# Layer 0 attention: query latent's weights first and by halves, routing table over two steps, two pairs' output weights split in the last batch

## The diff under test

- Start: the slabs of the query latent's weights are loaded first (the context after three slabs), their high parts made by ScalarE after the first deviation, their low parts by GpSimd, into the space of the context's parts. The product is made for the first 400 tokens between the transposes of the later batches, and for the other 400 after them. The first pair's weights get their high parts earlier.
- Routing table: `early_places` moves into the first pair, `early_hits` (split off from `early_tables`) into the second; the matmuls stand behind the second pair, and what follows them comes at the end of the second pair on VectorE and is awaited in the third.
- Output: in the last batch ScalarE makes the high parts of two pairs' slabs instead of one, the first pair's fused weights are made in it, in PSUM banks 2 and 3, and split in it, with that pair's two heads.

```diff
     # sync: order of loads
+        for n in range(3):
+            slab(n)
         sp.dma_start(self.ctx_raw[:, :, :], c.a["ctx"][0, :, :, :]).then_inc(self.s("ctx_landed"), 16)
-        for n in range(self.FIRST):
-            slab(n)
...
+        slab(3)
     # pool
-        pool.wait_ge(self.s("ctx_landed"), 16)
-        pool.tensor_copy(self.ctx_hi[:, :, :], self.ctx_raw[:, :, :]).then_inc(self.s("ctx_hi"), 1)
-        self.context_low(pool, 0)
-        for n, place in ((0, self.KVC), (1, self.KR)):
+        for n in range(2):
+            pool.wait_ge(self.s("w_hi"), n + 1)
+            pool.tensor_tensor(self.dq_lo[:, n, :], self.w_raw[:, n, :], self.dq_hi[:, n, :], ALU.subtract).then_inc(
+                self.s("w_split"), 1)
+        for n, place in ((2, self.KVC), (3, self.KR)):
             self.slab_landed(pool, n)
...
+            if isinstance(j, int) and j == 0:
+                pool.wait_ge(self.s("ctx_landed"), 16)
+                pool.wait_ge(self.s("qc_units"), 2)
+                pool.tensor_copy(self.ctx_hi[:, :, :], self.ctx_raw[:, :, :]).then_inc(self.s("ctx_hi"), 1)
+                self.context_low(pool, 0)
     # pe
-        for b in range(B):
-            self.norm.back(pe, b)
-        wait_for_input(c, pe, self)
-        pe.wait_ge(self.s("w_split"), self.FIRST)
+        def query_latent(m, h):
+            pe.wait_ge(self.s("w_split"), m + 1)
+            self.norm.wait_low(pe, 4 * h + 4)
...
+        half_back(self.norm, pe, 0)
+        for m in range(2):
+            query_latent(m, 0)
+            self.norm.back(pe, 4 + 2 * m)
+            self.norm.back(pe, 5 + 2 * m)
+        for m in range(2):
+            query_latent(m, 1)
...
-            if isinstance(j, int) and j == 1:
-                for st in c.early:
-                    st.table_pe(c, pe)
...
-            if isinstance(j, int) and j == 1:
+            if not isinstance(j, int) or j > 1:
                 pe.wait_ge(c.sem("tables"), 2)
...
+            if isinstance(j, int) and j == 1:
+                pe.wait_ge(self.s("ql_copied"), 3)
+                for st in c.early:
+                    st.table_pe(c, pe)
...
-        fuse_output(0, 0)
     # pe_batch, last batch, last group, between transposes and values
+            else:
+                self.pe_fuse_output(c, pe, 0, 0)
     # act
-        for h in range(2):
-            half_act(self.norm, act, h)
+        norm.deviation(act, 0)
+        for m in range(2):
+            self.slab_landed(act, m)
+            act.activation(self.dq_hi[:, m, :], self.w_raw[:, m, :], ACT.Copy).then_inc(self.s("w_hi"), 1)
+        norm.normalise(act, 0)
...
+        norm.deviation(act, 2)
+        high(0, self.FIRST)
...
+        for x in range(1, 3):
+            high(x, self.FIRST + x)
     # act, last batch
+            for n in ((0, 1, 2), (3,), (4, 5), ())[m]:
+                self.high_last(act, 0, n // 3, n // 3, n % 3)
...
+                act.wait_ge(self.s("o_copied"), b * 4 + 1)
+                act.activation(self.o_hi[:, 0, 0, :], self.q_latent_of(c, 0), ACT.Copy).then_inc(self.s("o_hi"), 1)
+                self.high_fused(c, act, 0, 0)
+                act.activation(self.o_hi[:, 0, 1, :], self.q_latent_of(c, 1), ACT.Copy).then_inc(self.s("o_hi"), 1)
     # dve
-        for st in c.early:
-            st.early_places(c, dve)
...
+            for st in c.early:
+                if isinstance(j, int) and j == 0:
+                    st.early_places(c, dve)
+                if isinstance(j, int) and j == 1:
+                    st.early_hits(c, dve)
...
-            if isinstance(j, int) and j == 0:
+            if isinstance(j, int) and j == 1:
                 for st in c.early:
                     st.early_tables(c, dve)
     # dve, last batch
+            if not more and m == 3:
+                self.low_output(c, dve, 0, 0, 0)
+                self.low_fused(c, dve, 0, 0)
+                self.low_output(c, dve, 0, 0, 1)
```

More of the change, by code:

```diff
@@ L1387, in early_places, with early_hits @@
         dve.wait_ge(step, 30)
-    def early_tables(self, c, dve):
-        g, k, e, step, tiles = self.groups, self.NAMES, self.experts, c.sem("places"), self.PLACES
+    def early_hits(self, c, dve):
+        g, k, step, tiles = self.groups, self.NAMES, c.sem("places"), self.PLACES
         n = g * k
@@ L1407, in early_tables @@
             c.sem("table_parts"), 1)
+    def early_tables(self, c, dve):
+        e, step, tiles = self.experts, c.sem("places"), self.PLACES
         dve.wait_ge(c.sem("table_units"), 1)
@@ L3133, in buffers @@
         self.ctx_hi, self.ctx_lo = (c.sb(own, n + x, [P, KD, CP], F32R) for x in ("_ctx_hi", "_ctx_lo"))
+        self.dq_hi, self.dq_lo = (x[:, :, :].rearrange("p k t -> p (k t)")[:, 0:2 * 512].rearrange("p (m n) -> p m n", m=2)
+                                  for x in (self.ctx_hi, self.ctx_lo))
         self.latent = c.sb(own, n + "_latent", [P, CP])
@@ L3223, in low @@
         def low(place, n, j=0):
-            pool.wait_ge(self.s("w_hi"), j * 3 + n + 1)
+            pool.wait_ge(self.s("w_hi"), j * 3 + n - 1)
             pool.tensor_tensor(self.w_lo[:, place, :], self.w_raw[:, n % 3, :], self.w_hi[:, place, :],
                                ALU.subtract).then_inc(self.s("w_split"), 1)
-        pool.wait_ge(self.s("ctx_landed"), 16)
-        pool.tensor_copy(self.ctx_hi[:, :, :], self.ctx_raw[:, :, :]).then_inc(self.s("ctx_hi"), 1)
-        self.context_low(pool, 0)
@@ L3230, in pool @@
-        for n, place in ((0, self.KVC), (1, self.KR)):
-            self.slab_landed(pool, n)
[L3232 to L3242, removed]
+        for n in range(2):
+            pool.wait_ge(self.s("w_hi"), n + 1)
+            pool.tensor_tensor(self.dq_lo[:, n, :], self.w_raw[:, n, :], self.dq_hi[:, n, :], ALU.subtract).then_inc(
+                self.s("w_split"), 1)
@@ new lines, in pool, with step @@
+        for n, place in ((2, self.KVC), (3, self.KR)):
+            self.slab_landed(pool, n)
+            pool.tensor_copy(self.w_hi[:, place, :], self.w_raw[:, n % 3, :]).then_inc(self.s("kv_hi"), 1)
+            pool.wait_ge(self.s("kv_hi"), n - 1)
+            pool.tensor_tensor(self.w_lo[:, place, :], self.w_raw[:, n % 3, :], self.w_hi[:, place, :],
+                               ALU.subtract).then_inc(self.s("w_split"), 1)
+        def step(j, q, more):
+            for x in range(3):
+                low(x, self.FIRST + x, j)
+            if isinstance(j, int) and j == 0:
[3 more added lines that the diff above has]
+                self.context_low(pool, 0)
@@ L3244, in pool, with last_step @@
+        def last_step(j, q, more):
+            for x in range(3):
+                n, cols = self.LAST + x, slice(0, 512 if x else 2 * P)
+                pool.wait_ge(self.s("w_hi"), j * 3 + n - 1)
+                pool.tensor_tensor(self.last_place(self.w_lo, q, x), self.w_raw[:, n % 3, cols],
+                                   self.last_place(self.w_hi, q, x), ALU.subtract).then_inc(self.s("w_split"), 1)
+        self.steps(pool, step)
         pool.wait_ge(self.s("ql_units"), self.HEADS)
@@ L3262, in pool, with last_place @@
         batches(pool, batch)
-        self.steps(pool, step(self.LAST))
+        self.steps(pool, last_step)
+    def last_place(self, w, q, x):
+        return w[:, x + 2 * q, :] if x else w[:, 0, 2 * P * q:2 * P * (q + 1)]
     def context_low(self, pool, b):
@@ L3297, in pe @@
             self.norm.turn(pe, b)
-        for b in range(B):
-            self.norm.back(pe, b)
-        wait_for_input(c, pe, self)
-        pe.wait_ge(self.s("w_split"), self.FIRST)
-        for m in range(2):
+        def query_latent(m, h):
+            pe.wait_ge(self.s("w_split"), m + 1)
+            self.norm.wait_low(pe, 4 * h + 4)
             for k in range(KD):
                 w = slice(k * P, (k + 1) * P)
[L3305 to L3308, removed]
+                mm = product(pe, [c.psum[:, 2 * m + h, 0:HALF]], self.dq_hi[:, m, w], self.dq_lo[:, m, w],
+                             [tuple(x[:, k, h * HALF:(h + 1) * HALF] for x in (c.xn_hi, c.xn_lo))], k == 0, k == KD - 1)
+            if h:
+                mm.then_inc(self.s("qc_units"), 1)
+        half_back(self.norm, pe, 0)
[5 more added lines that the diff above has]
+            query_latent(m, 1)
         pe.wait_ge(self.s("qc_lo"), 2)
@@ L3354, in fuse_output @@
         def fuse_output(j, q):
[L3356 to L3362, removed]
+            if not isinstance(j, int) or j > 1:
+                pe.wait_ge(self.s("out_w_lo"), j)
+            self.pe_fuse_output(c, pe, j, q)
         def out(j, q, more):
@@ L3390, in last_unit, with fused_bank, pe_fuse_output @@
             mm.then_inc(self.s("out_units"), 1)
-        fuse_output(0, 0)
         pe.wait_ge(self.s("o_copied"), B * 4)
         self.steps(pe, out)
+    def fused_bank(self, j):
+        return 2 if isinstance(j, int) and j == 0 else 4
+    def pe_fuse_output(self, c, pe, j, q):
+        pe.wait_ge(self.s("w_split"), j * 3 + self.LAST + 3)
```

(82 more changed lines are left out.)

## The computation

```python
def _L0_xattn_ref(q, kv, seg_id, W_kvc, W_dq, W_uq, W_qr, W_uk, W_kr, W_uv, W_o):
    kv_c = kv @ W_kvc                      # 512 -> 128
    q_c = q @ W_dq                         # 512 -> 192, "query latent"
    q_nope = (q_c @ W_uq).reshape(b, lq, H, HD).transpose(0, 2, 1, 3)
    q_rope = (q_c @ W_qr).reshape(b, lq, H, R).transpose(0, 2, 1, 3)
    k_nope = (kv_c @ W_uk).reshape(b, lk, H, HD)
    v = (kv_c @ W_uv).reshape(b, lk, H, HD)
    k_rope = kv_c @ W_kr
    ...
    out = jnp.einsum('bhqk,bkhd->bqhd', attn, v).reshape(b, lq, H * HD)
    return out @ W_o

x = x + _L0_xattn_ref(_layernorm(x, axis=-1), ctx_2048, ...)
...                                        # seven more stages
x = x + _L3_ffn_ref(_layernorm(x, axis=-1), L3_ffn_topk_idx, L3_ffn_topk_weight, ...)
```

## Where the time went without the edit

| | us |
|---|---|
| median of 3 runs | 2352.18 (2352.13 to 2353.78) |
| profiled execution, its own time | 2344.26 |
| span of the profiled execution | 2342.4 |
| TensorE busy (PE) | 2071.5 (88%) |
| VectorE busy (DVE) | 1086.6 (46%) |
| ScalarE busy (ACT) | 910.5 (39%) |
| GpSimd busy (POOL) | 495.7 (21%) |

### One profiled run, no edit

How to read it: one execution, slowest core, us unless ns; L and a number is a source line. 1 busy time by engine, 2 the same in 40 slices (tenths; PEclk the granted TensorE clock), 3 DMA queues, 4 the chain that set the end, 5 groups by cost and what they waited for, 6 DMA issues and landing times.

```text
span 2342.4 us, 39238 instructions
## 1 busy us (share of the span) xinstructions
PE 2071.5 (88%) x14719; PEld 1668.7 (71%) x14719; DVE 1086.6 (46%) x2401; ACT 910.5 (39%) x1738; POOL 495.7 (21%) x358
## 2 busy tenths in 40 slices
PE   5989999897896798996878999799978999989996
PEld 5976666687444777784567777799977999845554
DVE  4447677565113255678725666423242555511111
ACT  3246556533221354556644555422243322222221
POOL 3233232231231311100031010033221111023332
PEclk7889999999898899997989999999998999989998
DMA  3210010125324221131010000122220100389995
GB/s 109 59 39 26 14 39 1 41 81 208 134 90 128 80 72 64 54 141 59 4 62 23 27 26 2 46 68 63 62 62 29 35 26 13 120 252 323 322 323 151
DMA packets 90860, 203.68 MB, mean 87 GB/s; under 512 B 9198, under 2 KB 14418, under 8 KB 88594
## 3 DMA queue, kind: packets, MB, share of 16 engines
q1 hardware_dynamic: 80562, 174.82, 22.8%
q0 software_dynamic: 10144, 26.75, 4.3%
HBM read 183.84 MB, written 19.53 MB: 87 GB/s over the span
## 4 chain that ended last, share of the span: by engine, by line
PE 67%; DMA 11%; DVE 9%; ACT 7%; issue 5%; POOL 1%; SPq 0%; ACTq 0%; DVEq 0%; POOLq 0%
PE psum L106 15%; PE psum L107 14%; PE psum L109 13%; DMA l3f_sum_dram<-l3f_y,l3f_rows 8%; PE psum L887 3%; PE psum L3466 2%; PE psum L2696 2%; PE psum L3436 2%; PE psum L2119 1%; PE psum L913 1%; PE psum L2924 1%; PE psum L1528 1%; PE psum L3452 1%; PE psum L2346 1%; DVE l2x_highest L2201 1%
## 5 line engine op out<-in xcount | busy, mean ns | idle before, releaser
L1528 PE MATMUL psum<-l3f_gate_up,l3f_x_turned 128*128 128x352 f32 x496 | 153.4, 463 | 0.8 <-ACT l3f_x_turned L1587 0.8
L1528 PEld LDWEIGHTS psum<-l3f_gate_up,l3f_x_turned 128*128 128x128 f32 x496 | 92.6, 192 | 47.7 <-issue 1.2
L3225 POOL TENSOR_TENSOR l0x_w_lo<-l0x_w_raw,l0x_w_hi 128x512 fp32r<-128x512 f32 x52 | 71.9, 1401 | 150.6 <-ACT l0x_w_hi L3478 126.2
L2160 ACT ACTIVATE l2x_probs<-psum,l2x_shift 100x361 f32<-100x361 f32 x128 | 64.9, 559 | 97.4 <-DVE l2x_shift L2205 96.2
L3580 ACT ACTIVATE l0x_probs<-l0x_probs,l0x_lowest 100x361 f32<-100x361 f32 x128 | 75.1, 588 | 59.9 <-DVE l0x_lowest L3744 59.7
L106 PE MATMUL psum<-xn_hi,l2f_w_gu_hi 128*128 128x400 f32 x256 | 90.4, 353 | 8.9 <-ACT l2f_silu L588 4.9
L1803 POOL TENSOR_TENSOR l2x_ctx_lo<-l2x_ctx_raw,l2x_ctx_hi 128x1448 fp32r<-128x1448 f32 x8 | 26.3, 3287 | 325.1 <-ACT l2x_ctx_hi L1811 325.0
L107 PE MATMUL psum<-xn_lo,l2f_w_gu_hi 128*128 128x400 f32 x256 | 89.4, 349 | 0.0
L1503 POOL DMA_INDIRECT l3f_sum_dram<-l3f_y,l3f_rows x31 | 49.2, 1587 | 179.6 <-DMA l3f_sum_dram<-l3f_y,l3f_rows 140.4
L1613 DVE TENSOR_TENSOR l3f_h<-l3f_silu,psum 128x352 f32<-128x352 f32 x31 | 16.2, 522 | 151.1 <-ACT l3f_silu L1600 151.1
L1554 PE MATMUL psum<-l3f_down,l3f_h_turned 128*128 128x512 f32 x186 | 85.1, 593 | 0.8 <-DVE l3f_h_turned L1619 0.8
(11 more groups left out here) (533 smaller groups left out, 6153.1 us busy)
## 6 DMA issues: line engine op xcount, KB each, us to landing
l3f_gate_up<-in_slabs_dram SPq DMA_DIRECT2D x31, 1280.0 KB, 8.1
l3f_down<-in_slabs_dram SPq DMA_DIRECT2D x31, 512.0 KB, 5.4
l0x_w_raw<-in_slabs_dram SPq DMA_DIRECT2D x52, 256.0 KB, 2.8
l0f_weights<-in_slabs_dram SPq DMA_DIRECT2D x8, 1536.0 KB, 17.5
l1x_piece<-in_bit_w_dram SPq DMA_DIRECT2D x8, 1024.0 KB, 6.5
l1f_raw<-in_bit_w_dram SPq DMA_DIRECT2D x8, 1024.0 KB, 8.9
l2f_raw_gu<-in_slabs_dram SPq DMA_DIRECT2D x32, 256.0 KB, 2.6
l3f_down<-in_slabs_dram SPq DMA_DIRECT2D x31, 192.0 KB, 7.1
```

The lines of the kernel that those rows point to most:

```text
L1528: mm = pe.matmul(c.psum[:, bank + x, 0:self.INNER], self.x_turned[:, t % 2, k, :], self.gate_up[:, q, at:at + self.INNER], start=k == 0, s ...
L2160: act.activation(self.probs[:, m % 2, g, :], c.psum[0:S, g, 0:C], ACT.Exp, bias=self.shift[:, g:g + 1], scale=self.SCALE).then_inc(self.s( ...
L3225: pool.tensor_tensor(self.w_lo[:, place, :], self.w_raw[:, n % 3, :], self.w_hi[:, place, :], ALU.subtract).then_inc(self.s("w_split"), 1)
```

## Timing with the edit

New time over old: 0.9891, so faster.

The changed kernel takes 2324.94 us (median of four; single executions 2321.26 to 2330.04) against 2352.15 us before (also of four; the table ahead has three of them): 27.2 us less. The ratio estimated from all executions is 0.9891 (95% interval 0.9875 to 0.9908), which is 21.6 to 29.4 us less. The profiled execution took 2321.26 us.

A forecast was written before the change was run, and what follows sets the result against it. TensorE, 88% busy, was taken to bound the kernel, so its standstills in layer 0's attention count. Gains of 9 + 4 + 9 = 22 us of 2352 gave 2330 us, range 2321 to 2340.

The forecast's parts named there:

- three places where TensorE stood still: Layer 0's attention: the start, the routing table's matmuls and the end of the last batch; 9 + 4 + 9 = 22 us.
- The start: Query latent's slabs split first, half its product run early; first pair at about 40 us, 9 us earlier.
- The routing table: Its 7.1 us of matmuls hidden behind another step; TensorE's loss of about 4 us goes, net gain 4 us.
- Some clock regained: Part of the routing table's net gain of 4 us, given no size of its own.
- The feared way to slower: VectorE's 8.2 us of table work blocks TensorE, ScalarE's load delays normalisation and last batch; near 2358 us, chance slower 0.03.
- The end of the last batch: TensorE's 7.86 us wait for the second pair's output weights and slow work after it; about 9 us go.
- Later stages simply move forward: Stages after the three places were to start earlier, with no gain or loss of their own in the sum.

## Afterwards

### Why the prediction was right

The forecast was 2330 us, 22 us less, from three places where TensorE stood still; measured were 2324.94 us, 27.2 us less, inside the range. The main cause is the one forecast, TensorE's standstills in layer 0's attention, together with the low clock behind them, which the forecast hardly counted: in the trace the third pair of heads starts 18.5 us earlier, the first output product 30.5 us and the last 27.0 us. Against the 22 us of the sum the start brought 4.5 us more, the table 1.0, the last batch 0.6 and the first batch 2.5, and the output loop took 3.5 back. That these misses partly cancel is luck. Point by point:

- The start was to bring 9 us and brought 10.7: the first pair starts at 38.67 instead of 49.41 us. With the product made in one piece behind all batches it starts at 44.11 us, so 5.4 us come from running half of the product between the batches. With the first pair's weights split late it starts at 40.46 us, 1.8 us later. The early split of the query latent's weights alone brings the product's start from 34.80 to 31.62 us, 3.2 us. If the three simply add, they make up 10.4 of the 10.7 us. Beyond that the first pair itself took 13.0 us and now takes 10.2, at a granted clock of 1.00 instead of 0.77. No term stood for these 2.8 us, so the start's term is the one that was mis-sized most: 13.5 us against 9. The clock goes with the wait ahead of the pair: where the wait of 4.10 us for GpSimd came back, with the start put back or with the first pair's weights split late, the pair took 12.9 and 13.3 us. With a wait of 1.95 us it took 10.2 us in two kernels, but 11.75 in two others, so some of the 2.8 us may be chance.
- The routing table was to bring 4 us net: a wait of about 4 us that goes away, less 1 us for VectorE's work in the new place. From the end of the first pair to the third pair the time went from 23.6 to 18.6 us, 5.0 less, so the size was nearly right, but not the reason. The waits nearly cancel: 3.84 us before, 3.35 after, because VectorE's first table work now stands ahead of the rotation's reads and takes 9.9 us (41.60 to 51.5), beside GpSimd's splits of the context and the weights, instead of 8.2. The gain is the clock: the table's matmuls alone went from 7.06 to 3.68 us, and the second pair's other matmuls gained another 1.1 us. With the table's work and matmuls alone put back in their old places, these matmuls took 6.88 us again behind a wait of 3.84 us. "Some clock regained" was in the forecast, without a number. The feared way to slower, VectorE's table work wholly in TensorE's way and ScalarE late with the normalisation, did not come: 3.35 of the 9.9 us reach TensorE, and the last batch's low part is done at 31.9 us as before (31.8).
- The end of the last batch was to bring about 9 us. The output product now starts 10.8 us after the last scores; with the output part alone put back it starts 20.4 us after them, so this part brings 9.6 us there and the term was right.
- "Later stages simply move forward" was wrong for the very next stage: each step of the output loop went from 11.09 to 11.65 us, 3.4 us in all in six steps, because TensorE's wait for VectorE went from 0.72 to 1.27 us. The first slab's copy on ScalarE has 256 columns now, GpSimd's subtraction starts before VectorE's second one instead of just after it, and VectorE's two subtractions take 2.44 instead of 1.88 us. With the copy cut in four pieces, which does the same work and delays GpSimd, the step took 11.08 us again and the last output product came 3.3 us earlier.
- Put back one at a time, the start cost 14.9 us, the table 15.7, the output 4.9, more than the 27.2 us together. The parts lean on one another: in the new start the table's work in its old place holds up the query latent itself (first pair at 45.57 instead of 38.67 us). Counted from the kernel before, the new start alone brings the third pair 2.6 us forward and the table's new place alone 7.2, both together 18.5.

What stays open: in the first batch the changed kernel gains about 2.5 us by its granted clock, which no run isolated, and which the kernel with the output part alone put back lost though its code is the same up to there. The times of single executions go with their clock: the four of the changed kernel took 2321.26 and 2322.02 us at mean granted clocks of 0.954 and 0.953, and 2327.87 and 2330.04 us at 0.951 and 0.950, so 2 or 3 us of clock in one trace are no safe credit to the change. And the two profiled executions differ by only 23.0 us at the end, though by 27.0 at the end of the attention. The larger part of that goes in layer 0's feed-forward, where a lead of 27.3 us becomes 25.0: TensorE waits there 10.7 us for a load of weights instead of 9.3 us for rows that are gathered. Which of the two comes last differs among the eight traces, and no run isolated it.

### What to carry to other kernels

Price a standstill of TensorE with what follows it: behind waits of about 4 us the following 10 us of matmuls took some 13 us here, and a short chain of matmuls behind such a wait took twice its time, so a wait of 4 us was worth 7. Ask which part of a change needs another one before adding their gains: two parts that bring 2.6 and 7.2 us alone brought 18.5 together. When work is moved to another place of an engine's queue, look at what GpSimd and VectorE then do at the same moment: a start moved by 0.2 us in a loop decided which of the two waited, 0.56 us in each step. And put work of the next stage into the last turn of the one before it, where its operands are already there.

### What the runs showed of the hardware

Two things. First, VectorE and GpSimd hold each other up on operations whose two inputs both lie in SBUF, and the order of arrival decides who waits: VectorE's subtraction of 800 columns took 0.98 us when it began first (GpSimd's was then stretched to 2.10 us at most, against 1.26 at least) and up to 1.54 us when GpSimd's was first; an operation of 0.42 us took 2.72 us beside a GpSimd subtraction of 3.29 us. A reduction, which has one such input, kept its time beside that same subtraction (0.59 us, 0.60 in the kernel before). The Trainium skill, page "SBUF — State Buffer", section "SBUF: two separate sides", says that the pair of ports which the two share is held by whoever starts first for its whole instruction, and that a VectorE operation with two SBUF inputs falls under it when GpSimd reads SBUF; these rows agree.

Second, the clock: the granted clock was 0.50 (1.2 GHz) in the table's matmuls behind a wait of 3.84 us and 1.00 (2.4 GHz) in the same matmuls with none ahead; the first pair ran at a mean of 0.74 to 0.77 behind waits of 4.10 and 4.11 us, at 0.86 with the query latent's product in one piece, behind one of 1.95 us, and at 1.00 in the changed kernel, behind one of the same length, so the wait just ahead doesn't settle it alone. The Trainium skill, page "TensorE: Matmul & The Clock Gate", section "What's actually happening", says that the clock has these two levels and is set by how busy the array has been; the rows agree on the two levels, and in them the low one comes behind standstills.
